# Edge attention stage: who adds each step's sums to the accumulator row

### What is the reference?

```python
s = einsum('edh,edh->eh', q[rows], k[cols])           # a score for each edge and head
m = segment_max(s, rows, num_segments=n)
e = exp(s - m[rows])
z = segment_sum(e, rows, num_segments=n)
attn = e / z[rows]
out = segment_sum(attn[:, None, :] * v[cols], rows, num_segments=n)
```

### What does the change do?

Each step's two one-hot matmuls now close the PSUM tile by themselves. VectorE then computes row = row * first + PSUM, where `first` is 1 if the step's window is that of the step before and 0 if it is new. The table of `first` is written to memory by the planning stage and loaded for each chunk, in place of a table of row numbers on TensorE. ScalarE's `keep` and the row of zeros are gone; the orders of ScalarE, TensorE and VectorE around them are other ones.

```diff
         def _(sp):
             ...
+                at(sp, acc_done, i - 2, CS, CS - 1)
+                sp.dma_start(first[:, s, :], k.FIRST[bass.ds(i * CS, CS)].partition_broadcast(P)).then_inc(first_in[s], 16)
...
-            def keep(i, u, at_row):
-                at(act, agg_ps, i, CS, u)
-                act.activation(acc[:, bass.ds(at_row, 1), :].rearrange("p a n -> p (a n)"), psA[:, u % 2, 0:VW], ACT.Copy)\
-                    .then_inc(acc_done, 1)
...
-            def sums(i, s, g, r):
+            def sums(i, s, g):
                 at(pe, pv_done, i, 4, g)
                 if g % 2 == 0:
                     at(pe, oh_done, i, 2, g // 2)
                 for u in (2 * g, 2 * g + 1):
                     at(pe, acc_done, i, CS, u - 2)
                     pe.matmul(psA[:, u % 2, 0:VW], oh[:, s, 2 * u, :], kv[:, s, 2 * u, C:KW], start=True, stop=False)
-                    pe.matmul(psA[:, u % 2, 0:VW], oh[:, s, 2 * u + 1, :], kv[:, s, 2 * u + 1, C:KW], start=False, stop=False)
-                    at(pe, acc_done, i, CS, u - 1)
-                    if u == 0:
-                        at(pe, fac_done, i, 1, 0)
-                    pe.matmul(psA[:, u % 2, 0:VW], k.ident[:], acc[:, bass.ds(r[u % 4], 1), :].rearrange("p a n -> p (a n)"),
-                              start=False, stop=True).then_inc(agg_ps, 1)
+                    pe.matmul(psA[:, u % 2, 0:VW], oh[:, s, 2 * u + 1, :], kv[:, s, 2 * u + 1, C:KW], start=False, stop=True)\
+                        .then_inc(agg_ps, 1)
...
         def _(pe): body(i, s)
                 pe.matmul(M1, ...)
+                if more:
+                    b = windows(mybir.EngineType.PE, i * CS + CS, 4)
+                    expand(i + 1, 1 - s, 0, b)
                 if not first_of(i):
-                    r = windows(mybir.EngineType.PE, i * CS - 4, 4, k.step_r)
-                    sums(i - 1, 1 - s, 2, r)
+                    sums(i - 1, 1 - s, 3)
                 at(pe, x2_done, i, 1, 0)
                 pe.matmul(M2, ...)
-                if not first_of(i):
-                    sums(i - 1, 1 - s, 3, r)
                 if more:
-                    expand(i + 1, 1 - s, 1, windows(mybir.EngineType.PE, i * CS + CS, 4))
+                    expand(i + 1, 1 - s, 1, b)
                 ...
                     expand(i + 1, 1 - s, 2, b)
-                r = windows(mybir.EngineType.PE, i * CS, 4, k.step_r)
-                sums(i, s, 0, r)
+                sums(i, s, 0)
+                sums(i, s, 1)
                 if more:
                     expand(i + 1, 1 - s, 3, b)
-                sums(i, s, 1, r)
+                sums(i, s, 2)
                 if more:
                     turn_scores(i + 1)
-                if inside(i + 2):
-                    expand(i + 2, s, 0, windows(mybir.EngineType.PE, i * CS + 2 * CS, 4))
...
+            def add(i, s, u, b):
+                if u == 0:
+                    loaded(dve, first_in[s], i, s)
+                row = acc[:, bass.ds(b, 1), :].rearrange("p a n -> p (a n)")
+                at(dve, agg_ps, i, CS, u)
+                at(dve, acc_done, i, CS, u - 1)
+                dve.scalar_tensor_tensor(out=row, in0=row, scalar=first[:, s, u:u + 1], in1=psA[:, u % 2, 0:VW],
+                                         op0=ALU.mult, op1=ALU.add).then_inc(acc_done, 1)
...
         def _(dve): body(i, s)
                 scans(i, s)
                 if old:
-                    weigh(i - 1, 1 - s, 2)
+                    weigh(i - 1, 1 - s, 3)
+                    add(i - 1, 1 - s, 5, before[0])
                 carries(i, s)
                 if old:
-                    weigh(i - 1, 1 - s, 3)
+                    add(i - 1, 1 - s, 6, before[1])
+                    add(i - 1, 1 - s, 7, before[2])
                 maxima(i, s)
                 ...
                 weigh(i, s, 0)
+                weigh(i, s, 1)
                 correct(i, b)
-                weigh(i, s, 1)
-                for g in range(1, 4):
-                    if more:
-                        score(i + 1, 1 - s, g)
+                if more:
+                    score(i + 1, 1 - s, 1)
+                add(i, s, 0, b[0])
+                add(i, s, 1, b[1])
+                weigh(i, s, 2)
+                if more:
+                    score(i + 1, 1 - s, 2)
+                add(i, s, 2, b[2])
+                add(i, s, 3, b[3])
+                if more:
+                    score(i + 1, 1 - s, 3)
+                add(i, s, 4, b[4])
```

More of the change, by code:

```diff
@@ L672, in plan_steps @@
             "padded", "copied", "summed", "step", "a_done", "b_done"))
-        gathered, steps_out, steps_in, lists_done, ends_done = (sem(x) for x in (
-            "gathered", "steps_out", "steps_in", "lists_done", "ends_done"))
+        gathered, steps_out, steps_in, first_done, lists_done, ends_done = (sem(x) for x in (
+            "gathered", "steps_out", "steps_in", "first_done", "lists_done", "ends_done"))
         ends_out, ends_in, flags_done, turn_ps, turn_sb, kept = (sem(x) for x in (
@@ L712, in _ @@
             sp.wait_ge(turn_sb, 2)
-            sp.wait_ge(kept, 16 * 3)
+            sp.wait_ge(first_done, 2)
+            sp.dma_start(row_of(k.FIRST), first[:]).then_inc(kept, 16)
+            sp.wait_ge(kept, 16 * 4)
         @block.gpsimd
@@ L776, in _ @@
             dve.wait_ge(steps_in, 32)
[L777 to L781, removed]
+            dve.memset(first[:, 0:1], 0.0).then_inc(first_done, 1)
+            dve.tensor_tensor(first[:, 1:NSP], bsr[:, 1:NSP], bsr[:, 0:NSP - 1], ALU.is_equal).then_inc(first_done, 1)
             dve.wait_ge(gathered, 16 * 2 * SC)
@@ L860, in edge_attention @@
     scale = float(DK) ** -0.5
-    LINKS = 10
+    LINKS = 11
     with ExitStack() as c:
@@ L872, in edge_attention @@
         relt = sb("relt", [P, 2, CT])
+        first = sb("first", [P, 2, CS])
         S = sb("S", [P, CT, HEADS])
@@ L886, in edge_attention @@
         set_done, table_in, q_in, zeroed = sem("set_done"), sem("table_in"), sem("q_in"), sem("zeroed")
-        rel_in, t3_in, flg_in = ([sem(f"{n}_in{s}") for s in range(2)] for n in (
-            "rel", "t3", "flg"))
+        rel_in, t3_in, flg_in, first_in = ([sem(f"{n}_in{s}") for s in range(2)] for n in (
+            "rel", "t3", "flg", "first"))
         kv_in = [[sem(f"kv_in{s}_{g}") for g in range(4)] for s in range(2)]
@@ L893, in edge_attention @@
             "mul_done", "s_done", "x1_done", "x2_done", "x3_done", "g_done", "pv_done", "acc_done"))
-        exp_done, oht_done, oh_done, oht_abs, oh_abs, fac_done = (sem(n) for n in (
-            "exp_done", "oht_done", "oh_done", "oht_abs", "oh_abs", "fac_done"))
+        exp_done, oht_done, oh_done, oht_abs, oh_abs = (sem(n) for n in (
+            "exp_done", "oht_done", "oh_done", "oht_abs", "oh_abs"))
         x_step, idx_done, relt_done = sem("x_step"), sem("idx_done"), sem("relt_done")
@@ L917, in inside, with windows @@
             return not isinstance(i, int) or i < NCH
-        def windows(engine, first, n, table=k.step_i):
+        def windows(engine, first, n):
             return nc.values_load_multi_w_load_instructions(
-                table[0:1, bass.ds(first, n)], engines=[engine], min_val=0, max_val=NT + 1 if table is k.step_r else NT - 1,
-                skip_runtime_bounds_check_because="the tables hold the window of each step, min(count, NT - 1), or NT + 1")[1]
+                k.step_i[0:1, bass.ds(first, n)], engines=[engine], min_val=0, max_val=NT - 1,
+                skip_runtime_bounds_check_because="the table holds the window of each step, made as min(count, NT - 1)")[1]
         @block.sync
@@ L951, in _ @@
         def _(pool):
-            pool.memset(acc[:, NT + 1, :], 0.0).then_inc(zeroed, 1)
             pool.memset(acc[:, 0, :], 0.0).then_inc(zeroed, 1)
@@ L982, in mask_nodes, with far_edges @@
                 act.activation(o, o, ACT.Relu, bias=k.ones[:, 0:1], scale=-1.0).then_inc(oht_done, 1)
-            def far_edges(i, s, tiles):
-                if tiles[0] == 0:
+            def far_edges(i, s, h):
+                if h == 0:
                     at(act, oh_done, i - 2, 2, 1)
@@ L988, in far_edges @@
                     at(act, relt_done, i, 1, 0)
[L989 to L992, removed]
+                at(act, agg_ps, i - 2, CS, CS // 2 * h + CS // 2 - 1)
+                for t in range(CS * h, CS * h + CS):
                     last = act.activation(oh[:, s, t, :], k.iota[:], ACT.Abs, bias=relt[:, s, t:t + 1])
-                if tiles[-1] % (CT // 2) == CT // 2 - 1:
-                    last.then_inc(oh_abs, 1)
+                last.then_inc(oh_abs, 1)
             def mask_edges(i, s, h):
@@ L1011, in _ @@
                 if i == 0:
-                    far_edges(0, 0, range(0, CT // 2))
-                    far_edges(0, 0, range(CT // 2, CT))
                     for h in range(2):
+                        far_edges(0, 0, h)
                         mask_edges(0, 0, h)
             def body(i, s):
```

(65 more changed lines are left out.)

### What does the profiler show before the change?

One profiled execution on the slowest core, in us unless ns is written; L12 is line 12 of the kernel. 1 busy time (PEld: TensorE's weight loads), 2 busy tenths in 40 slices (PEclk: granted clock), 3 DMA queues, 4 the chain that ended last, 5 costly groups with the idle time before them and its releaser, 6 DMA issues. The chain is left out here.

```text
span 11988.4 us, 125103 instructions
## 1 busy us (share of the span) xinstructions
PE 6415.4 (54%) x26695; PEld 4296.9 (36%) x26696; DVE 6317.3 (53%) x12365; ACT 2245.3 (19%) x4925; POOL 5969.0 (50%) x6145
## 2 busy tenths in 40 slices
PE   4666988898987599999995000000044000000699
PEld 2334666666666355555553000000033000000477
DVE  5866777777777677777785444444322000005232
ACT  1114566656651011111110000000000000000122
POOL 1215666666650444444453777777611677762100
PEclk8778999999999798999996555555555555555799
DMA  2116677667752111111112566666511111111100
GB/s 68 50 61 202 207 208 210 208 207 207 211 172 81 59 33 36 34 34 37 33 33 75 204 207 206 206 206 206 184 51 50 28 10 10 10 9 48 31 17 13
DMA packets 552726, 1247.23 MB, mean 104 GB/s; under 512 B 175552, under 2 KB 323221, under 8 KB 535831
## 3 DMA queue, kind: packets, MB, share of 16 engines
q0 software_dynamic: 296736, 704.79, 21.4%
q1 hardware_dynamic: 219477, 261.40, 6.7%
q10 hardware_dynamic: 36288, 278.41, 6.2%
HBM read 943.79 MB, written 307.57 MB: 104 GB/s over the span
## 5 line engine op out<-in xcount | busy, mean ns | idle before, releaser
L964 POOL DMA_INDIRECT e_kv<-KV,e_idx x1712 | 1633.2, 954 | 754.4 <-issue 482.8
L2315 POOL DMA_INDIRECT s_x<-XN,s_idx x1612 | 1558.8, 967 | 540.1 <-issue 490.9
L1603 POOL DMA_INDIRECT SD<-o_pay,o_pos x1024 | 1152.2, 1125 | 1163.6 <-DVEq L45 696.5
L2029 PE MATMUL psY_f<-w_f,H_f 128*128 128x512 f32 x3200 | 1447.5, 612 | 0.0
L2557 POOL DMA_INDIRECT t_gr<-G,t_idx x1088 | 1026.6, 944 | 346.7 <-issue 346.7
L1320 PE MATMUL j_ps_s<-j_diag_s,ones 128*128 128x128 f32 x2 | 0.8, 500 | 2076.7 <-DVE j_diag_s L1283 2076.7
L1069 PE MATMUL e_psQ<-QA,e_oht 128*128 x3424 | 895.6, 407 | 193.8 <-issue 105.8
L1320 PE MATMUL j_ps_g<-j_diag_g,ones 128*128 128x128 f32 x2 | 0.8, 501 | 1669.1 <-DVE j_diag_g L1283 1669.1
L2029 PEld LDWEIGHTS psY_f<-w_f,H_f 128*128 128x128 f32 x3200 | 620.8, 197 | 747.3 <-issue 747.3
L2336 DVE SCALAR_TENSOR_TENSOR s_x<-s_x,s_same 128x256 f32<-128x256 f32 x1488 | 724.3, 487 | 155.5
L1647 DVE SCALAR_TENSOR_TENSOR o_eq<-o_dbf,o_dc,o_ahead 128x128 bf16<-128x128 f32 (+7 forms) x1024 | 776.7, 814 | 11.5 <-ACT o_dbf L1688 0.3
(11 more groups left out here) (561 smaller groups left out, 12758.4 us busy)
## 6 DMA issues: line engine op xcount, KB each, us to landing
PS<-s_x ACTq DMA_DIRECT2D x124, 1664.0 KB, 6.4
o_db<-in_L_ffn_edge_index_dram ACTq DMA_DIRECT2D x128, 512.0 KB, 3.7
e_relb<-REL SPq DMA_DIRECT2D x107, 512.0 KB, 6.1
e_kv<-KV,e_idx POOLq DMA_INDIRECT x1712, 3.8
s_x<-XN,s_idx POOLq DMA_INDIRECT x1612, 3.0
hold<-T3D SPq DMA_DIRECT2D x107, 192.5 KB
t_gr<-G,t_idx POOLq DMA_INDIRECT x1088, 2.4
SD<-o_pay,o_pos POOLq DMA_INDIRECT x1024
```

Source lines behind the costliest of these rows:

```text
L964: pool.indirect_dma_start(kv[:, s, t, :], None, k.KV, bass.IndirectOffsetOnAxis(ap=idx[:, s, t:t + 1], axis=0)).then_inc(kv_in[s][g], 16)
L1603: pool.indirect_dma_start(self.k.SD, bass.IndirectOffsetOnAxis(ap=self.pos[:, s, j:j + 1], axis=0), self.pay[:, s, j, :], None).then_inc(s ...
L2029: last = pe.matmul(psY[:, h, b, :], H[:, m, i * P:(i + 1) * P], w2[:, m, e:e + 2, :].rearrange("p e n -> p (e n)"), start=(m == 0), stop=( ...
L2315: pool.indirect_dma_start(x[:, s, j, :], None, k.XN2, bass.IndirectOffsetOnAxis(ap=idx[:, s, j:j + 1], axis=0)).then_inc(x_in[s], 16)
```

### How fast was the old version?

| | before |
|---|---|
| median of 3 runs | 11984.98 us (11979.47 to 11991.67) |
| the profiled execution | 11989.98 us |
| its span | 11988.4 us |
| VectorE busy over the span | 6317.3 us (53%) |
| TensorE busy (matmuls) | 6415.4 us (54%) |
| ScalarE busy | 2245.3 us (19%) |
| GpSimd busy | 5969.0 us (50%) |
| L1089, identity matmuls | 1712 passes, 562.6 us |
| from 1000 to 3000 us: busy TensorE / VectorE / ScalarE | 1800.13 / 1519.31 / 1202.30 us |

### What was expected?

VectorE's chain was taken to bound the first edge stage. Adds 4.0 + waits 0.5 - given back 0.6 = 3.9 us a chunk, times 107 about 415 us: 12,390 us, range 12,270 to 12,480; slower 0.92.

### Did it help?

Slower: a run takes 6.0% more time than it did.

The changed kernel takes 12705.45 us (median of 8 runs, 12696.8 to 12713.01) against 11981.17 us for the kernel before beside it (8 runs, 11974.77 to 11992.52): a ratio of 1.0603, 95% interval 1.0591 to 1.0614, or 724 us. The direction was forecast; the size was not: the range ended at 12,480 us.

The account below looks back on a forecast made before the run.

Parts of the forecast that it names:

- the prediction's terms for waits: First edge stage, per chunk: 0.5 us more for the adds' waits, 0.6 us given back elsewhere.
- VectorE's chain: First edge stage: scans, carries, maxima, exponent, weighting and next scores on VectorE close each chunk; VectorE busy 18.24 of 23.59 us.
- TensorE's 90% load: Rival in the stage: TensorE is the real bound, adds fill VectorE's 5.35 us, ending near 11,900 us; chance of faster 0.05.
- eight adds: VectorE, each chunk: eight three-operand operations of 264 columns, one operand from PSUM, about 0.5 us each, 4.0 us a chunk.
- the adds' waits: VectorE: each add waits for its predecessor and its window's row number, perhaps 0.5 us more a chunk.
- ScalarE's relief: ScalarE loses eight 0.39 us copies a chunk; it mostly waited and isn't on the chain, so worth nothing.
- the waits for the turned scores and the first carry matmul (M1): VectorE: the first adds stand where it waited for these two, giving back about 0.4 us a chunk.
- shorter sums: TensorE's sums get shorter without the identity matmuls; part of the 0.6 us a chunk given back.
- the wait for the second carry matmul (M2): VectorE's wait of about 2 us stays: M2 still stands behind an expansion and the last two steps' sums.
- TensorE's terms: TensorE, each chunk: eight identity matmuls (16 passes) removed, some 0.22 us a pass, 3.5 us.

### Why was the prediction right in direction and too small?

The measured outcome, 724 us more (12705.45 against 11981.17 us), has two causes of like size. A chunk grew by 6.6 us, from 23.9 to 30.5 us, where 3.9 us were forecast.

One cause is what the prediction had: VectorE, whose chain closes each chunk, was given eight operations of 486 ns. Over 2000 us in the middle of the stage VectorE's busy time rose from 18.2 to 21.6 us a chunk.

The other cause it had not: VectorE's time without work rose from 5.7 to 8.9 us a chunk, where the prediction's terms for waits (0.5 us more, 0.6 us less) have it fall by 0.1 us. The changed order puts an expansion (the eight passes on TensorE that spread queries to four tiles of the next chunk), at half clock, ahead of sums that VectorE's adds now wait for. With the expansion put back to where the kernel before had it and eight spare matmuls a chunk, whose results nobody reads, holding the clock at 0.96, the kernel took 12262.32 us. VectorE's busy time stayed at 21.6 us a chunk and its time without work fell to 4.8 us. So 443 of the 724 us belong to order and clock together, and 281 us remained.

- **That VectorE's chain, not TensorE's 90% load, bounds the stage: right.** Eight operations of 474 ns a chunk added to VectorE in the kernel before, which nobody waited for, cost 362 us, part of it through a clock of 0.93 instead of 0.97. Shorter adds (224 instead of 486 ns) in the changed kernel gave 168 us back.
- **That eight adds cost about 0.5 us each, 4.0 us a chunk: right in size.** An add measured 486 ns; VectorE's busy time rose by 3.5 us in the chunks compared (18.24 to 21.73 us), somewhat less, as neighbouring operations overlap at their edges in the timeline (one starts at 2009.93 us and takes 0.21 us, the next starts at 2010.07 us).
- **That the adds' waits, for their predecessor and for row numbers, cost 0.5 us a chunk: a term far too small.** VectorE stood idle 5.6 us a chunk before its adds (368.7 us over 66 chunks), of which 0.2 us (13.2 us) for the predecessor and nearly all the rest for TensorE's sums. In the chunk read, 4.6 us stand before the adds of steps 6 and 7.
- **That ScalarE's relief is worth nothing: wrong, but small.** VectorE's wait for the exponent, 0.79 us a chunk before (66.2 us over 84 chunks), is zero after. Before, ScalarE started the exponent 2.05 us after the end of VectorE's last operation ahead of it (2016.74 to 2018.79 us), behind edge masks and copies; after, 0.15 us (2018.13 to 2018.28 us). Which part of ScalarE's work made the difference was not tried.
- **That the waits for the turned scores and the first carry matmul (M1) would shrink, and TensorE's sums with them, by 0.6 us together: about right as a sum, half wrong in its parts.** The 0.4 us for the two waits measured 0.44 us; the 0.2 us for shorter sums no row shows. The wait for M1 fell from 0.96 us a chunk (80.3 us over 84 chunks) to nothing. The wait for the turned scores grew, from 0.65 us (55.0 over 84) to 1.17 us (77.1 over 66). In the chunk read the scores stood ready at 2005.79 us and the scan started at 2006.59 us, 0.80 us later, where the kernel before took 0.10 us for this step (2007.62 to 2007.72 us); so the delay is on VectorE's side. VectorE now loads eight row numbers at the start of a chunk, where it loaded one. That these loads are the cause was not tried.
- **That the wait for the second carry matmul (M2), about 2 us, stays as it is: the step that failed.** The prediction saw that M2 stands behind an expansion and two sums, but it carried the wait of the kernel before over without pricing what had been put ahead of it. That wait was 1.65 us in the chunk read and 1.5 us on average (124.4 us over 84 chunks). The last two adds wait in its place now, and VectorE stood 4.20 + 0.40 us there. With the expansion moved behind M2 alone, 271 us came off; with it moved a chunk ahead, 354 us. In both kernels the clock rose as well, to 0.85, so these are not the price of the order alone.
- **The clock was left out.** All of TensorE's terms were taken at the clock of the kernel before, 1.00 in the chunk read. The change takes sixteen passes a chunk away (0.22 us apart in the trace of the kernel before, 3.5 us) and moves the expansion out of the gap before M1, so that TensorE stands idle 2.19 us there and 1.62 us ahead of the turned exponent. The expansions behind these waits ran at a granted clock of 0.50, that is 1.2 GHz, and took 3.78 us instead of 1.99 us. Twelve spare matmuls a chunk alone, in the waits, brought the clock from 0.78 to 0.95 and took 247 us off. Filling the gap before M1 with the expansion itself was not enough: there it still ran at 0.53 and took 3.66 us. The Trainium skill, in TensorE: Matmul & The Clock Gate, Part 1: The HAM clock gate (the "warmup" mystery), says that the array gets its full clock or half of it by how busy TensorE has lately been; the trace agrees, with 1.00 and 0.50 inside one chunk.

The parts don't add up on their own: 247 us for the spare matmuls and 354 us for the place of the expansion make 601 us, and both together gave 443 us; the move alone had already raised the clock from 0.78 to 0.85, so the two gains overlap. Nor are the 281 us left purely the adds' time: VectorE has 3.4 us more work a chunk there and 1.0 us less time without work than before, with the exponent's wait gone and the sums of two steps still at half rate. How much of the loss is the adds' duration alone stays open within these marks: cutting 2.1 of their 3.9 us a chunk gave 168 us, and a load of 3.8 us a chunk on VectorE cost 362 us in the kernel before, with some half clock of its own in it.

### What carries over to other kernels?

Before moving work off an engine that looks full, ask which engine closes the loop. Here TensorE was busy 90% of a chunk and gave back 3.5 us, and the chunk grew all the same; VectorE, busy 77%, charged 3.4 us for 3.8 us of spare work. Price the matmuls behind a new wait at the lower clock as well: here an expansion came shortly behind an idle time of 2.19 us and took 1.8 us longer (3.78 instead of 1.99 us). And when the engine that closes the loop becomes the reader of a result that another engine used to read, look at what stands in front of that result in its producer's order.

### What did the runs show of the hardware that was not expected?

Adding matmuls whose results nobody reads made a kernel faster by 247 us (12705.45 to 12458.57 us), and on top of the better order by 89 us (12351.26 to 12262.32 us). And the clock can fall without one matmul being taken away or moved: with eight more VectorE operations a chunk in the kernel before, it was 0.93 instead of 0.97 over 2000 us of the stage. In one chunk TensorE's wait for the scores was 2.32 us, and the expansion behind it ran at 0.50 and took 3.77 us. That kernel's time also moved with the clock from one execution to the next: 12242.04 us at a mean granted clock of 0.745, and 12333.85 to 12348.5 us in the other four at 0.733 to 0.736. The Trainium skill, in TensorE: Matmul & The Clock Gate, section Loop structure matters more than you think, has VectorE emptying PSUM without harm to the clock where the next matmuls follow at once; in this stage the next matmul waited for VectorE, and the granted clock behind the wait was 0.50.
